# An attention layer with per-sequence adapters: K, Q and V from x, with folded weights

## What was changed

In the opening, W is loaded untransposed and multiplied with Wk, Wq and Wv (`fold`); the products and those of the adapters' B are split into high and low parts (`folded`) and take the place of the weights. In each block the h groups are gone: 13 groups are left, and each K, Q and V group has the four pieces of x and a fifth one of xa. x has two buffers, one for even and one for odd blocks. The windows are cut anew.

```diff
-XA, HG, KG, QG, VG = 0, 1, 5, 9, 13
-GROUPS = 17
-WINDOWS = [range(XA, KG), range(KG, QG + 1), range(QG + 1, VG + 1), range(VG + 1, GROUPS)]
+XA, KG, QG, VG = 0, 1, 5, 9
+GROUPS = 13
+FOLDED = ["Wk", "Wq", "Wv"]
+FOLD = KD + 1
+WINDOWS = [range(XA, KG + 3), range(KG + 3, QG + 2), range(QG + 2, VG + 1), range(VG + 1, GROUPS)]
...
+        X = [(keep["x_hi"], keep["x_lo"]), (keep["h_hi"], keep["h_lo"])]
...
+        fold_bank = [SB[:, i, :] for i in range(4)] + [DB[0][:], OX[:, 0, :], OX[:, 1, :], DB[1][:]]
...
@@ ScalarE
-                    if k < KG:
-                        act.activation(h_hi[:, k - HG, :], bank[:], ACT.Copy).then_inc(s_hhi, 1)
-                    elif k < VG:
+                    if k < VG:
                         n = k - KG
...
+                def folded(w, g):
+                    n = w * FOLD + g
+                    act.wait_ge(s_fold, n + 1)
+                    dst = w_hi[FOLDED[w]][:, g, :] if g < KD else B_hi[FOLDED[w]][:]
+                    act.activation(dst, fold_bank[n % 8], ACT.Copy).then_inc(s_foldhi, 1)
...
@@ TensorE
+                def fold(w):
+                    name = FOLDED[w]
+                    for c in range(KD):
+                        pe.wait_ge(s_wlo, WPLACE[f"{name}{c}"] + 1)
+                        for g in range(KD):
+                            n = w * FOLD + g
+                            if c == 0 and n >= 8:
+                                pe.wait_ge(s_foldlo, n - 7)
+                            m = slice(g * P, (g + 1) * P)
+                            last = three(fold_bank[n % 8], [((n_hi["W"][:, c, m], n_lo["W"][:, c, m]),
+                                                             (n_hi[name][:, c, :], n_lo[name][:, c, :]))],
+                                         more=c < KD - 1, before=c > 0)
...
+                    three(fold_bank[n % 8], [((N_hi[:, c, :], N_lo[:, c, :]), (n_hi[name][:, c, :], n_lo[name][:, c, :]))
+                                             for c in range(KD)]).then_inc(s_fold, 1)
...
-                    elif k < KG:
-                        m = slice((k - HG) * P, (k - HG + 1) * P)
-                        pairs = [((w_hi["W"][:, c, m], w_lo["W"][:, c, m]), (x_hi[:, c, :], x_lo[:, c, :])) for c in chunks]
                     elif k < VG:
...
-                        pairs = [((w_hi[w][:, c, m], w_lo[w][:, c, m]), (h_hi[:, c, :], h_lo[:, c, :])) for c in chunks]
+                        pairs = [((w_hi[w][:, c, m], w_lo[w][:, c, m]), (x_hi[:, c, :], x_lo[:, c, :])) for c in chunks]
+                        low = (B_hi[w][:, m], B_lo[w][:, m]), (xa_hi[:], xa_lo[:])
                     else:
...
-                    lora = HG <= k < KG
+                    lora = k != XA
...
-                        last = three(out, [((B_hi[:, m], B_lo[:, m]), (xa_hi[:], xa_lo[:]))], before=True)
+                        last = three(out, [low], before=True)
...
                 def opening(dense, ahead):
+                    for w in range(3):
+                        fold(w)
                     for k in range(VG + 3):
                         mm(*dense, k)
...
@@ VectorE
-                    elif k < KG:
-                        dve.wait_ge(s_hhi, blk(ii, p, KD, k - HG + 1))
-                        v.tensor_tensor(h_lo[:, k - HG, :], DB[b][:], h_hi[:, k - HG, :].bitcast(F32), ALU.subtract)\
-                         .then_inc(s_free[b], 1)
                     else:
                         n = k - KG
```

More of the change, by code:

```diff
@@ L57 @@
 SWAP = [i ^ 1 for i in range(32)]
-XA, HG, KG, QG, VG = 0, 1, 5, 9, 13
-GROUPS = 17
-LATER = ["Wk", "Wq", "Wv", "Wo"]
-WINDOWS = [range(XA, KG), range(KG, QG + 1), range(QG + 1, VG + 1), range(VG + 1, GROUPS)]
+XA, KG, QG, VG = 0, 1, 5, 9
[3 more added lines that the diff above has]
+WINDOWS = [range(XA, KG + 3), range(KG + 3, QG + 2), range(QG + 2, VG + 1), range(VG + 1, GROUPS)]
 X_LOAD = [(), (0, 1), (2, 3), ()]
@@ L76, in sem, with adapter @@
             return ctx.enter_context(nc.semaphore(name))
-        names = ["W", "Wk", "Wq", "Wv", "Wo"]
-        w_hi, w_lo = {}, {}
+        w_hi, w_lo, B_hi, B_lo = {}, {}, {}, {}
         def weight(n):
             w_hi[n], w_lo[n] = sb(f"{n}_hi", [P, KD, D], F32R), sb(f"{n}_lo", [P, KD, D], F32R)
+        def adapter(n):
+            B_hi[n], B_lo[n] = sb(f"B{n}_hi", [P, D], F32R), sb(f"B{n}_lo", [P, D], F32R)
         base = nc.sbuf_base
-        weight("Wq")
+        adapter("Wk")
+        adapter("Wq")
+        A_hi, A_lo = sb("A_hi", [P, KD, P], F32R), sb("A_lo", [P, KD, P], F32R)
         weight("Wv")
-        B_hi, B_lo = sb("B_hi", [P, D], F32R), sb("B_lo", [P, D], F32R)
+        adapter("Wv")
+        K_odd = sb("KT1", [P, KD, BLK])[:]
         weight("Wo")
-        K_odd = sb("KT1", [P, KD, BLK])[:]
         x1 = [sb(f"x1_{i}", [P, D]) for i in range(2)]
         xf = sb("xf", [P, 2, HALF])
+        PT = [sb(f"PT{i}", [P, KD, P]) for i in range(2)]
         assert nc.sbuf_base == base + 4 * KS * PIECE
-        weight("W")
         weight("Wk")
-        A_hi, A_lo = sb("A_hi", [P, KD, P], F32R), sb("A_lo", [P, KD, P], F32R)
+        weight("Wq")
+        spare = sb("spare", [P, 2 * D])
+        v_at = nc.sbuf_base
         V = sb("V", [P, UNITS, 2, H // 2, 2 * DH])
         Q_odd = sb("QT1", [P, KD, BLK])[:]
-        PT = [sb(f"PT{i}", [P, KD, P]) for i in range(2)]
         xfT = sb("xfT", [P, KD, P])
+        probs_at = nc.sbuf_base
+        probs = sb("probs", [P, 2, KD, 2, T])
+        n_hi, n_lo = {"W": w_hi["Wo"]}, {"W": w_lo["Wo"]}
+        n_hi["Wk"] = n_hi["Wv"] = nc.alloc_sbuf_tensor_at("first_hi", [P, KD, D], F32R, offset=v_at)
+        n_lo["Wk"] = n_lo["Wv"] = nc.alloc_sbuf_tensor_at("first_lo", [P, KD, D], F32R, offset=v_at + 4 * KD * D)
+        n_hi["Wq"], n_lo["Wq"] = keep["h_hi"], keep["h_lo"]
+        N_hi, N_lo = [nc.alloc_sbuf_tensor_at(f"adapter_{n}", [P, KD, P], F32R, offset=probs_at + o)
+                      for n, o in (("hi", 0), ("lo", 4 * KD * P))]
         assert nc.sbuf_base == base + 8 * KS * PIECE
@@ L106, in stage_attention @@
         raw = keep["rows"][0:2]
-        x_hi, x_lo, h_hi, h_lo, xa_hi, xa_lo = [keep[n] for n in ("x_hi", "x_lo", "h_hi", "h_lo", "xa_hi", "xa_lo")]
+        X = [(keep["x_hi"], keep["x_lo"]), (keep["h_hi"], keep["h_lo"])]
+        xa_hi, xa_lo = keep["xa_hi"], keep["xa_lo"]
         KT = [keep["big"][:, 0:KD * BLK].rearrange("p (k n) -> p k n", k=KD), K_odd]
@@ L114, in stage_attention @@
         rot = [keep["rows"][2], keep["rows"][3], sb("rot2", [P, BLK])]
-        probs = sb("probs", [P, 2, KD, 2, T])
         o_hi, o_lo = sb("o_hi", [P, KD, P], F32R), sb("o_lo", [P, KD, P], F32R)
@@ L145, in stage_attention @@
         s_free = [sem(f"projection_bank_free{i}") for i in range(2)]
-        s_xahi, s_xalo, s_hhi = sem("xa_hi_done"), sem("xa_lo_done"), sem("h_hi_done")
+        s_xahi, s_xalo = sem("xa_hi_done"), sem("xa_lo_done")
+        s_fold, s_foldhi, s_foldlo = sem("folded"), sem("folded_hi"), sem("folded_lo")
         s_cosd, s_swp = sem("cos_part"), sem("swapped")
@@ L164, in stage_attention @@
         hid = raw
[L166 to L183, removed]
-        WPLACE = {n: i for i, (n, *_) in enumerate(WLOADS)}
@@ L185, in stage_attention, with part, whole @@
-        STAGED_AFTER = {"Wq": "A", "Wv": f"W{KD - 1}", "Wo": "Wq"}
-        s_wraw = [sem(f"weight_raw_{n}") for n in WPLACE]
+        flat = lambda t: t.rearrange("p a b -> p (a b)")
+        fold_bank = [SB[:, i, :] for i in range(4)] + [DB[0][:], OX[:, 0, :], OX[:, 1, :], DB[1][:]]
+        def part(name, src, hi, lo, stage, c):
+            return (f"{name}{c}", src.rearrange("(k p) m -> p k m", p=P)[:, c, :], hi[:, c, :], lo[:, c, :],
+                    stage[:, c * D:(c + 1) * D])
+        def whole(name, src, hi, lo, stage):
+            return (name, src.rearrange("(k p) m -> p k m", p=P), hi[:], lo[:], stage[:])
@@ new lines, in stage_attention @@
+        WLOADS = []
+        for c in range(KD):
+            WLOADS += [part("W", a["W"], n_hi["W"], n_lo["W"], flat(QT[0]), c),
+                       part("Wk", a["Wk_T"], n_hi["Wk"], n_lo["Wk"], flat(KT[1]), c)]
+        WLOADS += [whole("B", a["B"], N_hi, N_lo, PT[1])]
+        WLOADS += [part("Wq", a["Wq_T"], n_hi["Wq"], n_lo["Wq"], flat(QT[1]), c) for c in range(KD)]
+        WLOADS += [part("Wv", a["Wv_T"], n_hi["Wv"], n_lo["Wv"], flat(KT[1]), c) for c in range(KD)]
+        WLOADS += [whole("A", a["A_T"], A_hi, A_lo, PT[0])]
@@ new lines, in stage_attention @@
+        WLOADS += [part("Wo", a["Wo_T"], w_hi["Wo"], w_lo["Wo"], flat(QT[1]), c) for c in range(KD)]
+        WPLACE = {n: i for i, (n, *_) in enumerate(WLOADS)}
+        STAGED_AFTER = {f"{n}{c}": f"{m}{c}" for n, m in (("Wv", "Wk"), ("Wo", "Wq")) for c in range(KD)}
+        s_wraw, LANDED = [], []
+        for n in WPLACE:
+            second = n in STAGED_AFTER
+            s_wraw.append(s_wraw[WPLACE[STAGED_AFTER[n]]] if second else s_lora if n == "A" else sem(f"weight_raw_{n}"))
```

(178 more changed lines are left out.)

## The program it belongs to

```python
def _L0_cond_ref(x, W, A, Bm, scalings, adapter_idx):
    H = jnp.einsum('btd,od->bto', x, W)
    A_b, B_b, s_b = A[adapter_idx], Bm[adapter_idx], scalings[adapter_idx]
    xa = jnp.einsum('btd,brd->btr', x, A_b)
    delta = jnp.einsum('btr,bor->bto', xa, B_b)
    return H + delta * s_b[:, None, None]
# attention, on X = the h above
Q = X @ Wq.T
K = X @ Wk.T
V = X @ Wv.T
Qr = _rope(Qh, cos, sin)
Kr = _rope(Kh, cos, sin)
scores = jnp.einsum('bhqd,bhkd->bhqk', Qr, Kr) * DH ** (-0.5)
# causal mask, softmax, times V, times Wo, plus x
```

## Baseline

| | before |
|---|---|
| time, median of three runs | 1903.83 us |
| time of the profiled execution | 1902.33 us |
| its span in the trace | 1900.4 us |
| TensorE matmul busy (PE) | 1846.0 us, 97% |
| TensorE weight load busy (PEld) | 1550.7 us, 82% |
| VectorE busy (DVE) | 856.4 us, 45% |
| ScalarE busy (ACT) | 596.3 us, 31% |
| GpSimd busy (POOL) | 514.1 us, 27% |
| mean granted TensorE clock | 0.993 |

### One profiled run, no edit

The page is one execution under the profiler, slowest core; times in us unless marked ns, Lnnn a source line. Parts: engine busy times, 40 slices in busy tenths (PEclk is TensorE's granted clock), DMA queues, the critical chain, the costliest instruction groups (busy, mean ns, idle before and its releaser), DMA issues. The chain is left out here.

```text
span 1900.4 us, 35129 instructions
## 1 busy us (share of the span) xinstructions
PE 1846.0 (97%) x12124; PEld 1550.7 (82%) x12125; DVE 856.4 (45%) x1464; ACT 596.3 (31%) x1073; POOL 514.1 (27%) x611
## 2 busy tenths in 40 slices
PE   7899999999999999999999999999999999999997
PEld 6677787777778778888888888888889999999996
DVE  5685867668676765512222121212232333332321
ACT  4334434343343652211111111111223333333322
POOL 3350522315133100065500000000014444444442
PEclk9999999999999999999999999999999999999999
DMA  5022222122122423102020110103044555544443
GB/s 176 20 69 70 76 62 76 58 69 75 52 87 90 146 79 114 67 1 67 1 69 24 43 56 11 67 0 114 0 175 89 120 124 119 126 82 81 77 78 45
DMA packets 75565, 140.40 MB, mean 74 GB/s; under 512 B 16866, under 2 KB 25954, under 8 KB 75330
## 3 DMA queue, kind: packets, MB, share of 16 engines
q1 hardware_dynamic: 57474, 101.52, 16.3%
q0 software_dynamic: 17984, 37.38, 11.1%
HBM read 86.10 MB, written 52.83 MB: 73 GB/s over the span
## 5 line engine op out<-in xcount | busy, mean ns | idle before, releaser
L1707 PE MATMUL pu<-s_w_hi 128*128 (+1 forms) x781 | 274.6, 352 | 6.4 <-issue 4.9
L1709 PE MATMUL pu<-s_w_hi,s_w_lo 128*128 (+1 forms) x781 | 267.6, 343 | 0.0
L1708 PE MATMUL pu<-s_w_lo,s_w_hi 128*128 (+1 forms) x781 | 267.0, 342 | 0.0
L1298 PE MATMUL pt<-x_hi,s_w_hi 128*128 128x512 f32 x656 | 255.6, 390 | 0.0
L1300 PE MATMUL pt<-x_hi,s_w_lo 128*128 128x512 f32 x656 | 255.4, 389 | 0.0
L1299 PE MATMUL pt<-x_lo,s_w_hi 128*128 128x512 f32 x656 | 255.4, 389 | 0.0
L1489 DVE TENSOR_TENSOR hidden<-hidden,pt 128x512 f32<-128x512 f32 x82 | 56.4, 688 | 424.7 <-ACT hidden L1241 424.6
L1241 ACT ACTIVATE hidden<-pt 128x512 f32<-128x512 f32 x82 | 49.0, 598 | 478.0 <-PE pt L1300 478.0
L1707 PEld LDWEIGHTS pu<-s_w_hi 128*128 128x128 f32 x781 | 147.7, 189 | 18.9 <-issue 8.8
L1797 DVE TENSOR_TENSOR s_w_lo<-pu,s_w_hi 128x384 fp32r<-128x384 f32 x71 | 39.6, 557 | 258.7 <-ACT s_w_hi L1687 258.7
L1709 PEld LDWEIGHTS pu<-s_w_hi,s_w_lo 128*128 128x128 f32 x781 | 147.8, 189 | 8.7
(11 more groups left out here) (252 smaller groups left out, 3671.8 us busy)
## 6 DMA issues: line engine op xcount, KB each, us to landing
e_raw<-in_expert_w SPq DMA_DIRECT2D x14, 704.0 KB, 5.5
s_w_raw<-in_shared_w SPq DMA_DIRECT2D x11, 768.0 KB, 5.4
x<-in_x SPq DMA_DIRECT2D x32, 256.0 KB, 3.5
x_rows<-x SPq DMA_DIRECT2D x32, 256.0 KB, 2.0
xf_rows<-xf SPq DMA_DIRECT2D x64, 128.0 KB, 2.5
xf_T<-xfT SPq DMA_DIRECT2D x32, 256.0 KB, 2.8
rows<-xf_T SPq DMA_DIRECT2D x32, 256.0 KB, 3.9
x1s<-x_rows SPq DMA_DIRECT2D x32, 256.0 KB, 4.9
```

The source lines that it names most:

```text
L1298: pe.matmul(out, lh, rh, start=first, stop=False)
L1707: pe.matmul(out, lh, w_hi[:, w], start=first, stop=False)
L1708: pe.matmul(out, lh, w_lo[:, w], start=False, stop=False)
L1709: return pe.matmul(out, ll, w_hi[:, w], start=False, stop=last)
```

## On the chip

New time over old: 1.0058, so slower.

The changed kernel takes 1915.29 us, the median of five runs (1910.49 to 1917.29), against 1902.98 us of the kernel before on the same chip (1902.0 to 1903.91). The ratio is 1.0058 with a 95% interval of 1.004 to 1.0075: slower by 0.6%.

A forecast was written before the change was run, and what follows sets the result against it. The prediction took TensorE to bound the kernel in the attention stage. Matmul count -2.7, window waits +24, rotation waits -6, opening and entry +1 summed to +16 us: 1920 us, between 1897 and 1936 us.

The forecast's parts named there:

- a wait of 2.3 us: Second and third windows: TensorE would newly wait some 2.3 us for VectorE's second normalization, twice a block over seven blocks.
- The discount: Second and third windows: the +32 us of added TensorE waiting was lowered to +24, as VectorE's operations vary.
- the new waits: Second and third windows: TensorE waiting for VectorE's second normalization in seven blocks, +32 us before being lowered to +24.
- Work taken back: Attention stage: scores stop waiting for the last rotation, 5.4 us in four blocks and about as much in others: -6 us.
- waits and entry together: Opening and entry: the opening's first waits and the entry's shorter cover were put at +1 us.
- The other side: Attention windows: VectorE's chain shortens without the h remainders, no new wait appears, near 1894 us; chance of faster 0.22.

## Review

### Why the prediction was right

The forecast was 1920 us, slower; measured were 1915.29 us, against 1902.98 us of the kernel before. In the loop TensorE's work on a block goes in four windows, one for each attention unit of 128 tokens. In a window VectorE has a chain of steps, from the remainder of o (the low part of what attention gave, `o_lo`) through masking and maximum (ScalarE makes the exponents) to the second normalization; steps of the rotation of K and Q, which VectorE and GpSimd share, stand in between. TensorE meanwhile makes projections, its cover, and then transposes the normalized probabilities.

**The main cause: the fold gives nothing in the sum, and the new windows are too short for VectorE's softmax chain.** The fold, W multiplied into Wk, Wq and Wv, adds 180 matmuls in the opening, and the blocks save 192. The twelve that are left are worth 2.7 us at 0.227 us each. The saving could have been larger by what TensorE no longer waits for in the opening. But of the 36 us that the matmuls gone from the windows are worth, 28 are lost there again: TensorE stands 26.5 us before the transposes for VectorE's second normalization, against 2.1 us before. With two of VectorE's rotation steps put later in its order, and no work changed, the kernel took 1882.6 us, 1.0% less than the kernel before. With the same short cover put into the kernel before, and no fold, that one took 1911.11 us instead of 1901.59.

**The mechanism, point by point.** The forecast took VectorE's chain at about 14.9 us in the second and third window and put TensorE at the second transposes after about 12.5 us. The trace shows 14.9 and 14.8 us, and the first transposes after 12.5 us, so the second were due at about 12.9. It gave a wait of 2.3 us; the gaps in these two windows are 1.89 and 1.64 us. It saw that the chain gets no shorter, though VectorE loses four subtractions in a block. The subtractions stood in the first window and at the head of the second, not in the chains of these two. The first group of a window has become longer, as the forecast said: VectorE stands idle for its eviction for 1.86 us in the second window instead of 1.54, and for 1.79 us in the third instead of 0.46.

**The discount was wrong.** The forecast worked out 32 us for the new waits and lowered them to 24 because VectorE's operations vary. The part of the run between the first and the last attention unit became 31.8 us shorter when the waits were removed by the reordering. The listed gaps of that kind are 25 us there, outside the entry (the first window of block 1). A gap begins at the modelled end of a record, though: from the first of the eight transposes to the matmul behind them it is 0.79 us start to start without a wait, in the reordered kernel, and 2.90 us with a gap of 1.89 in the changed one, so that wait costs 2.11. At this rate fourteen waits make some 28 us. Two of them (at 219.8 and 554.7 us) are followed by stretches at a granted clock of 0.50, 220.4 to 223.8 and 554.9 to 558.3 us, which cost half their length, together 3.4 us; the reordered kernel has none outside the entry. That fits the remaining 4 us, but it was not tested apart.

**Work taken back.** The scores' wait for the last rotation was forecast to give 6 us, from 5.4 us in four blocks and about as much in the others. This was misread: 2.5 of the 5.4 us are one wait in the opening. In all it was 9.2 us, of which 6.7 lay between the first and the last unit, and it is gone, so the size was about right. The reason given, that the rotation now comes before the second normalization, is not needed for it. With that step put behind the normalization again (1891.3 us) no such wait came back. GpSimd ends the rotation at 238.67 us there, just before the scores:

```profile
237.07 1.60 POOL L625 TENSOR_TENSOR big<-big,rows 128x512 f32<-128x512 f32 x1
```

```profile
238.73 0.91 PE L722 MATMUL score_banks<-big 32*64 32x64 f32 x64
```

**The opening was mis-sized.** By the forecast's count 156 more matmuls run there, 35 us, and waits and entry together got +1 us. Up to the first unit's o remainder, 147 more matmuls stand in the trace (405 instead of 258), 33.4 us, and the time grew by 20.2. These are TensorE's waits in the kernel before that lie there, in full or in part:

```profile
PE ps L610 <- DVE x_lo L873: 5.9, 1, 5.9
PE score_banks L679 <- POOL big L588: 5.4, 4, 2.5
...
PE ps L610 <- DVE x_lo L848: 3.1, 1, 3.1
PE ps L610 <- DVE W_lo L868: 2.8, 4, 1.5
...
PE ps L610 <- issue: 1.5, 1, 1.5
```

In the changed kernel TensorE is busy without a listed gap from 5.59 to 92.8 us, so the waits for pieces of W, for the end of h and for the rotation (2.5 us of the second line) are gone; all waits up to the first unit fall from 16.5 to 10.1 us. About 28 matmuls of the kernel before ran there at half pace, 0.2 us more each, against six or seven after. The two make some 11 of the 13 us. The slow matmuls are in part chance of the execution. In the kernel before with the shorter cover, whose opening is the same, those between 66 and 76 us ran at full pace and the first unit came at 85.6 us instead of 87.9; in the changed kernel with one step reordered it came at 110.1 instead of 108.1. No run changed the opening alone, so its account rests on these traces.

**The sum closes.** With the waits in the windows removed, the part from the first to the last attention unit is 39.6 us shorter than before. The 159 matmuls are 36 us. TensorE's listed waits in this part fall from 13.7 to 7.6 us, 6.1 less: 6.7 for the scores and some 0.9 of smaller ones are gone, while the entry, where the cover also became shorter, has 3.4 us where it had 1.9. Against this stand some 3 us for the stretch at half the clock in the entry (118.9 to 125.8 us), which the kernel before has not. Two errors of the forecast, the opening too dear by 13 to 14 us and the windows too cheap by 8, mostly cancelled: the direction was reasoned, but that the number came within 5 us is in part luck.

**The other side.** The strongest way to a faster kernel was named as VectorE's chain ending in time, near 1894 us. It did not happen in the change, but it is what the order of VectorE's steps decides: 1882.6 us with the two steps put later.

### What to carry to other kernels

Work that moves out of a software pipeline also moves out of what it covered: before matmuls are taken from a window, count what stands between the producer's start and its consumer, and the chain on the other engine in between, each in us. If the chain is the longer one, move those of its steps that nobody waits for yet behind it, or to where their input has arrived; here two reordered steps on VectorE took the changed kernel from 1915.29 to 1882.6 us, 1.6% of the time. A precomputed product saves only its uses less its own cost, and with eight blocks 192 matmuls saved against 180 added is almost nothing.

### What the runs showed of the hardware that was not expected

**VectorE stretched by GpSimd.** The subtraction of the row maximum takes 0.69 us in a fourth window, where no rotation runs; that of the second half of the heads takes 1.65 us in the second and third. In the changed kernel (timelines of VectorE, then of GpSimd) it starts within a rotation's addition:

```profile
212.73 1.65 DVE L978 TENSOR_TENSOR probs<-probs,rmax 128x512 f32<-128x512 f32 x1
...
248.80 0.69 DVE L978 TENSOR_TENSOR probs<-probs,rmax 128x512 f32<-128x512 f32 x1
```

```profile
212.54 1.30 POOL L625 TENSOR_TENSOR big<-big,rows 128x512 f32<-128x512 f32 x1
```

That addition ends at 213.84, and VectorE's instruction 0.54 us later, as if most of it ran only then. The Trainium skill, page "SBUF — State Buffer", section "Who interferes with whom", says that a VectorE instruction with two SBUF inputs and a GpSimd instruction that reads SBUF contend for a shared pair of ports, which is an exclusive lock; the trace agrees, with the 0.96 us more. This stretch lies in the chain that TensorE waits for, but it was there before the change too. In the run with both rotation steps put later the two no longer meet, and the subtraction takes 0.69 us; the first half's normalization takes 1.16 instead of 0.69 us there, beside another addition of GpSimd:

```profile
205.94 0.69 DVE L978 TENSOR_TENSOR probs<-probs,rmax 128x512 f32<-128x512 f32 x1
...
209.93 1.16 DVE L988 TENSOR_TENSOR probs<-probs,rinv 128x512 f32<-128x512 f32 x1
```

The two together are some 0.5 us of the 3.6 us by which the chain became shorter there; without them it would still have ended before TensorE came to the second transposes.

**Half the clock after a wait.** After the gap of 1.89 us that ended at 219.76 us, the next matmuls of the changed kernel are 0.43 us apart instead of 0.23, up to 223.6 us (timeline of TensorE), and the granted clock of that stretch is 0.50, the lower level of 1.2 GHz:

```profile
220.58 0.63 PE L648 MATMUL ps<-x_lo,Wq_hi 128*128 128x512 f32 x1
221.01 0.63 PE L649 MATMUL ps<-x_hi,Wq_lo 128*128 128x512 f32 x1
```

Behind an equal gap that began at 297.5 us they stay at full pace, so not every wait is followed by it. The stretch from 184.3 to 263.9 us has a granted clock of 0.98 in the changed kernel and 1.00 with both steps put later. The five timed runs of the changed kernel are consistent with this as a source of their scatter: 1910.49 and 1910.83 us at a mean clock of 0.994, 1915.29 to 1917.29 us at 0.990 or 0.991. The difference of 0.003 to 0.004 over the span is 6 to 8 us of full clock, about the distance between the two groups. The loss itself is not the clock's: at the same mean clock of 0.994 later runs of the kernel before took 1900.35 to 1901.2 us and the changed one 1910.49 and 1910.83, some 10 us more. No run here took the clock apart from the waits, so how much of the scatter it makes stays open. In the first 20 us, at last, some matmuls were also 0.43 us apart in both kernels, while the granted clock of that stretch reads 1.00: there the spacing tells the pace, the column does not.
